# Weighting and summing both experts' rows by TensorE with diagonal matrices, in the last stage of a graph and mixture-of-experts kernel

## The chip, the cores and the metric

The kernel runs on one core of a Trainium2 chip. The metric is the device time of one execution in microseconds (us). TensorE is called PE, VectorE DVE, ScalarE ACT, GpSimd POOL, and SyncE SP.

## What is computed

The input x has 8 x 1024 rows (nodes, later tokens) of 128 numbers, and adj is an adjacency matrix of each of the 8 graphs. Cut to what matters:

```python
x = x + gnn(adj, layernorm(x))                  # maxima over neighbours, a linear layer, relu
n = layernorm(x)                                # called m in the kernel
topk_vals, topk_idx = top_k(n @ gate_w + gate_b, 2)
topk_w = softmax(topk_vals)
expert_out = relu(n @ w1[e] + b1[e]) @ w2[e] + b2[e]      # for the two chosen e of 16
moe = topk_w[0] * expert_out[first] + topk_w[1] * expert_out[second]
y = n + moe
out = x + (y - mean(y)) / sqrt(var(y) + 1e-5) * gamma + beta
```

Everything that the change touches lies in the last three lines: n, the two experts' rows of each token and their two weights are there, and y, its normalization and the final sum are to be made.

## The kernel before, in words

The 8192 tokens are 64 tiles of 128 (a token per partition), and four tiles make one of 16 groups. The program is four blocks, one behind the other, with a barrier of all engines between them: `maxima_and_tokens` (the graph layer, the gate and the sorting of tokens into queues by expert), `general_path` (left out at once with these inputs), `experts`, and `results`. All are written in a language in which each engine has its own list of instructions, in the order of the code, and the engines meet only at semaphores.

`experts` takes 144 tiles of 128 queued rows, two to a step, in 72 steps. A step loads the rows (SP), turns them (PE, L1988), copies the turned ones (ACT `keep_x`, L2029), multiplies by w1 (PE, L1998), applies bias and relu (ACT, L2037, four of them), multiplies by w2 (PE, L2008), adds b2 (DVE, L2079) and writes the rows to `chosen_rows` in DRAM by an indirect DMA (POOL, L1972). ACT's list holds `keep_x(k)` and then `relu(k - 1)`.

`results` takes the 16 groups one after the other. `got` is a ring of 5 groups for the fetched rows of both experts (two DMAs of 256 KB for a group), `y` a ring of 5 groups, and `sum_ps` a ring of 3 PSUM banks. For a group:

- SP fetches the rows for five groups ahead, once `y_ready` says that their place in the ring is free, and stores the finished group.
- ACT `weigh_first` (L2187) multiplies the first expert's rows by their weight into `partial`, four instructions of 128x128.
- PE adds `m_all` (L2173) and `partial` (L2175) in PSUM, by multiplications with the identity, 128x512 each.
- DVE `add_second` (L2226) adds the second expert's rows times their weight to that sum and writes y. Then DVE `statistics` (L2236) and `aggregate` (L2245) give mean and variance, ACT `deviation` (L2195) the square root, DVE `invert` (L2252) and `scales` (L2256) the factors, ACT `normalize` (L2200) applies them in place, and DVE `times_gamma` (L2262) and `add_x` (L2268) end the group. beta was added to x earlier.

DVE's list is a loop over k that works on three groups at once:

```python
for k in range(GROUPS + 2):
    if k < GROUPS: add_second(k)
    if 1 <= k < GROUPS + 1: invert(k - 1)
    if k < GROUPS: statistics(k)
    if 1 <= k < GROUPS + 1: scales(k - 1)
    if k < GROUPS: aggregate(k)
    if k >= 2: times_gamma(k - 2); add_x(k - 2)
```

ACT's loop is `weigh_first(k + 2)`, `deviation(k)`, `normalize(k - 1)`. A matmul of float32 stands in the trace as two records (and two weight loads), and each row of the timeline gives the number of records with its x.

Of the kernel before, what the change touches and what calls it, by code (L numbers as in the profile page):

```python
# [36 lines left out]
F32 = mybir.dt.float32  # L37
# [5 lines left out]
ALU = mybir.AluOpType  # L43
# [99 lines left out]
Y_RING = 5  # L143
STORE_LAG = 2
# [28 lines left out]
def build(nc, x, adj, adj_t, W, b, gate_w, gate_b, w1, b1, w2, b2, gamma, beta, small, priority, counting,  # L173
          marks, moe_small, gate_consts, nowhere_rows, out):
    with ExitStack() as ctx:
# [39 lines left out]
        experts(nc, nowhere, params, beta_sb, x_sb, const, tile_row, tile_expert, rows_in, chosen_rows)  # L215
        results(nc, gamma, const, out, x_sb, m_all, weight_all, chosen_rows, eps)
# [1693 lines left out]
def experts(nc, nowhere, params, beta_sb, x_sb, const, tile_row, tile_expert, rows_in, chosen_rows):  # L1910


    with ExitStack() as ctx:
# [108 lines left out]
        def _(act):  # L2022
# [17 lines left out]

            for k in range(MOE_STEPS + 1):
                if k < MOE_STEPS:
                    keep_x(k)
                if k >= 1:
                    relu(k - 1)
# [53 lines left out]
def results(nc, gamma, const, out, x_sb, m_all, weight_all, chosen_rows, eps):  # L2099

    with ExitStack() as ctx:  # L2101
# [9 lines left out]
        partial = sb("partial", [P, 3, GT, C])  # L2111
# [6 lines left out]
        sum_ps = [ctx.enter_context(nc.psum_tensor(f"sum_ps{k}", [P, GT, C], F32)) for k in range(3)]  # L2118
# [3 lines left out]
        first_ready = sem("first_ready")  # L2122
        partial_ready = sem("partial_ready")
# [42 lines left out]
        @block.tensor  # L2166
        def _(pe):
            t = nc.tensor
            for i in range(GROUPS):
                dst = sum_ps[i % 3][:]  # L2170
                if i >= 3:
                    pe.wait_ge(y_ready, i - 2)
                t.matmul(dst, ident, m_all[:, group_tiles(i), 0:C], start=True, stop=False)  # L2173
                pe.wait_ge(first_ready, i + 1)
                t.matmul(dst, ident, partial[:, i % 3, :, :], start=False,  # L2175
                         stop=True).then_inc(partial_ready, 1)

        @block.scalar
        def _(act):
            s = nc.scalar  # L2180

            def weigh_first(i):
                if i >= 3:
                    act.wait_ge(partial_ready, i - 2)
                act.wait_ge(fetched[i % FETCHES], 16 * 2 * (i // FETCHES + 1))
                for a in range(GT):
                    ins = s.activation(partial[:, i % 3, a, :], got[:, i % FETCHES, 0, a, :], ACT.Copy,  # L2187
                                       scale=weight_all[:, 0, i * GT + a:i * GT + a + 1])
                ins.then_inc(first_ready, 1)
# [122 lines left out]
```

## Time and profile before

| | |
|---|---|
| median of 3 runs | 1036.39 us (1034.47 to 1036.71) |
| profiled execution | 1037.94 us, its span 1035.8 us |
| PE, DVE, ACT, POOL busy | 820.0, 783.2, 557.4, 408.3 us |
| mean granted TensorE clock | 0.926 of full |
| `experts`, first to last instruction | 758.7 to 960.7 us |
| `results`, first to last instruction | 965.5 to 1033.2 us |

The span runs from the first to the last instruction of the trace; the profiled execution's own time lies 2.1 us above it. Times within the span are given from its start. A row of the timeline is: start, duration in us, engine, line, operation, output<-input, shapes, how many instructions are merged, and in brackets the idle time of the engine before it and what ended it. Instructions of one engine overlap by some 0.05 to 0.15 us, so the time an instruction takes up in its engine's list is read from start to start, not from its duration.

### The profile page before, as it was taken

The numbers are of one execution on the slowest core, as the hardware profiler recorded it, in microseconds if no ns is written. First come the engines' busy times: TensorE is split into PE (matmuls) and PEld (weight loads), VectorE is DVE, ScalarE is ACT, GpSimd is POOL, SyncE is SP. The second block draws the span as 40 slices with busy tenths as digits, with TensorE's granted clock in tenths as the row PEclk, the third lists the DMA queues.
The fourth block names the chain that finished last, engine by engine and source line by source line (L and its number), as shares of the span: only waits on it lengthen the run. The fifth ranks groups of instructions, "written<-read, shape, count | busy, mean of one in ns | idle before, by whom it ended". The sixth has DMA issues, their size and how long they took to land. (4 is left out here: it accounts for less than half of the span.)

```text
span 1035.8 us, 17162 instructions
## 1 busy us (share of the span) xinstructions
PE 820.0 (79%) x4909; PEld 472.7 (46%) x4909; DVE 783.2 (76%) x2008; ACT 557.4 (54%) x1273; POOL 408.3 (39%) x386
## 2 busy tenths in 40 slices
PE   4788899979999998999998799862048888887552
PEld 1333444434544544545444344452047787776110
DVE  4667889887789897879887878768137777765398
ACT  5564754744764762765863356432026565554486
POOL 0000000740003684123475057756617777777000
PEclk9999999989999998999998899985569999999697
DMA  6453222322123322322321011182113333332673
GB/s 210 155 170 115 88 76 82 102 64 82 62 62 102 100 82 67 85 100 62 105 70 35 21 31 46 49 247 72 54 46 102 106 103 103 104 97 82 183 214 101
DMA packets 97120, 99.36 MB, mean 96 GB/s; under 512 B 12857, under 2 KB 71362, under 8 KB 96898
## 3 DMA queue, kind: packets, MB, share of 16 engines
q1 hardware_dynamic: 81682, 70.22, 23.0%
q0 software_dynamic: 12480, 26.63, 8.2%
q10 hardware_dynamic: 2864, 1.39, 0.5%
q8 instruction: 42, 0.69, 0.3%
q14 instruction: 52, 0.43, 0.1%
HBM read 70.72 MB, written 27.48 MB: 95 GB/s over the span
## 5 line engine op out<-in xcount | busy, mean ns | idle before, releaser
L1282 DVE TENSOR_TENSOR best<-unit_ps,best 128x1024 f32<-128x1024 f32 x144 | 175.5, 1220 | 83.5 <-PE unit_ps L882 82.8
L1085 ACT ACTIVATE chain_ps<-chain_ps 128x512 f32<-128x512 f32 x288 | 163.1, 580 | 119.3 <-PE chain_ps L851 118.7
L749 POOL DMA_INDIRECT rows_in<-token_rows,slot x128 | 140.2, 1095 | 133.3 <-DVE slot L1488 97.0
L881 PE MATMUL unit_ps<-shared,parts 128*128 128x512 f16 x448 | 171.3, 382 | 6.0 <-DVE best L1282 3.0
L1972 POOL DMA_INDIRECT chosen_rows<-o_sb,target x144 | 144.6, 1004 | 69.1 <-issue 36.1
L882 PE MATMUL unit_ps<-shared,parts 128*128 128x512 f16 x448 | 170.9, 381 | 0.0
L736 POOL DMA_INDIRECT heavy_got<-scaled_table,heavy_nbr x100 | 118.4, 1184 | 98.9 <-DVE heavy_nbr L1363 69.6
L840 PE MATMUL chain_ps<-shared,parts 128*128 128x512 f16 x320 | 125.3, 392 | 4.5 <-ACT chain_ps L1085 3.1
L841 PE MATMUL chain_ps<-shared,parts 128*128 128x512 f16 x320 | 125.3, 392 | 0.0
L1040 ACT CAST shared<-rank_ps 128x512 f16<-128x512 f32 x120 | 70.8, 590 | 93.9 <-PE rank_ps L816 89.0
L2037 ACT ACTIVATE hT<-h_ps,params_at 128x128 f32<-128x128 f32 x288 | 82.4, 369 | 70.7 <-PE h_ps L1998 69.3
L1262 DVE TENSOR_SCALAR shared<-shared 128x4096 f16<-128x4096 f16 x96 | 117.1, 1228 | 0.6 <-ACT shared L1034 0.6
L849 PE MATMUL chain_ps<-shared,parts 128*128 128x512 f16 x288 | 112.8, 392 | 0.0
L851 PE MATMUL chain_ps<-shared,parts 128*128 128x512 f16 x288 | 112.2, 389 | 0.0
L722 POOL DMA_INDIRECT heavy_got<-in_adj,heavy_adj_row x4 | 4.3, 1084 | 250.6 <-DVE heavy_adj_row L1346 250.6
L2057 DVE COPY params_at<-shared 128x643 f32 x144 | 74.2, 517 | 36.6 <-DVE o_sb L2079 18.4
L1998 PE MATMUL h_ps<-xT,params_at 128*128 128x128 f32 x576 | 82.0, 286 | 18.4 <-issue 10.9
L1998 PEld LDWEIGHTS h_ps<-xT,params_at 128*128 128x128 f32 x576 | 71.4, 195 | 30.2 <-issue 21.8
L2008 PE MATMUL o_ps<-params_at,hT 128*128 128x128 f32 x576 | 76.8, 276 | 0.3 <-ACT hT L2037 0.3
L1988 PE MATMUL xT_ps<-const,x_in 128*128 128x128 f32 x144 | 29.6, 288 | 55.0 <-DMA x_in<-rows_in 53.6
L881 PEld LDWEIGHTS unit_ps<-shared,parts 128*128 128x128 f16 x448 | 44.4, 99 | 61.5 <-issue 6.2
L2008 PEld LDWEIGHTS o_ps<-params_at,hT 128*128 128x128 f32 x576 | 70.9, 194 | 0.5 <-ACT hT L2037 0.5
(206 smaller groups left out, 1313.9 us busy)
## 6 DMA issues: line engine op xcount, KB each, us to landing
adj_sb<-in_adj_t SPq DMA_DIRECT2D x31, 1024.0 KB, 5.3
x_in<-rows_in SPq DMA_DIRECT2D x144, 65.0 KB
got<-chosen_rows SPq DMA_DIRECT2D x31, 256.0 KB, 3.2
scaled_table<-n_next SPq DMA_DIRECT2D x8, 512.0 KB, 3.3
out<-y SPq DMA_DIRECT2D x16, 256.0 KB, 2.2
chosen_rows<-o_sb,target POOLq DMA_INDIRECT x144, 2.3
rows_in<-token_rows,slot POOLq DMA_INDIRECT x128, 2.4
shared<-in_L_ffn_w SPq DMA_DIRECT2D x1, 2048.0 KB, 8.7
```

The source lines that it names most:

```text
L736: pool.indirect_dma_start(out=got[:, k, :], out_offset=None, in_=tables[pair].rearrange("b r c -> (b r) c"), in_offset=bass.IndirectOffset ...
L749: pool.indirect_dma_start(out=rows_in, in_=m_all[:, q * GT + a, :], in_offset=None, out_offset=bass.IndirectOffsetOnAxis(ap=slot[:, q % SL ...
L840: t_.matmul(dst, parts[:, h, HI, run, :], m, start=(s == 0), stop=False, skip_group_check=True)
L841: ins = t_.matmul(dst, parts[:, h, LO, run, :], m, start=False, stop=(s == STEPS), skip_group_check=True)
L881: t_.matmul(dst, parts[:, h, HI, run, :], m, start=(run == runs[0]), stop=False)
L882: ins = t_.matmul(dst, parts[:, h, LO, run, :], m, start=False, stop=(run == runs[-1]))
L1085: s_.activation(chain_ps[:, bank, :], chain_ps[:, bank, :], ACT.Relu).then_inc(relued, 1)
L1262: v.tensor_scalar(mask[:, rank % MASK_RING, :, :], code[:, q % CODE_RING, :, :], HIT + rank + 1, None, ALU.is_equal).then_inc(mask_made, 1)
L1282: v.tensor_tensor(mine, unit_ps[n % 2][:], mine, ALU.max).then_inc(unit_used, 1)
L1972: pool.indirect_dma_start(out=chosen_rows, in_=o_sb[:, slot, u, :], in_offset=None, out_offset=bass.IndirectOffsetOnAxis(ap=target[:, slot ...
L1998: ins = t.matmul(h_ps[k % 2][:, f, u, :], at[:, k % AT_RING, u, W1_AT + f * P:W1_AT + (f + 1) * P], xT[:, k % 2, u, :], start=True, stop=True)
L2008: ins = t.matmul(o_ps[k % 2][:, u, :], hT[:, k % 2, f, u, :], at[:, k % AT_RING, u, W2_AT + f * C:W2_AT + (f + 1) * C], start=(f == 0), st ...
```

## The change

The sum n + w0 r0 + w1 r1 is made by PE alone. A multiplication of rows by a diagonal matrix of their weights weighs them, so for each tile two diagonal matrices are made, and PE accumulates three products in one PSUM bank: the identity with `m_all` (one of 128x512 for a group, as before) and, for each of the four tiles, the first diagonal with the first expert's rows and the second diagonal with the second's (128x128 each).

- The 64 first diagonals are made by ACT in `experts`, one in each of the first 64 steps, between `keep_x(k)` and `relu(k - 1)`.
- The 64 second diagonals are made by DVE at the start of `results`, all ahead of its loop, into the memory of the experts' weights, which is free by then.
- `weigh_first` (ACT), `add_second` (DVE) and the matmul with `partial` (PE) go, and `partial` with them.
- `sum_ps` has 6 banks. `statistics` and `normalize` read PSUM; `normalize` writes y into SBUF and takes over the wait for the stores of the y ring. PE waits for `z_ready` of six groups before, for the fetched rows and for the second diagonals, and raises `y_ready`.
- In DVE's loop `statistics(k)` comes first, then `invert(k - 1)` and `scales(k - 1)` next to each other, then `aggregate(k)`.

```diff
@@ constants @@
+SUMS = 6
@@ build @@
+        first_diagonals = sb("first_diagonals", [P, TILES, P])
+        second_diagonals = shared[:, 0:2 * TILES * P].bitcast(F32).rearrange("p (t i) -> p t i", t=TILES)
...
@@ -2038,9 +2043,14 @@
                                            bias=at[:, k % AT_RING, u, B1_AT + f:B1_AT + f + 1])
                 ins.then_inc(relu_ready, 1)
 
+            def first_diagonal(t):
+                s.activation(first_diagonals[:, t, :], ident, ACT.Copy, scale=weight_all[:, 0, t:t + 1])
+
             for k in range(MOE_STEPS + 1):
                 if k < MOE_STEPS:
                     keep_x(k)
+                if k < TILES:
+                    first_diagonal(k)
                 if k >= 1:
                     relu(k - 1)
 
@@ -2108,19 +2118,17 @@
         ident = const[:, 0:P]
         gamma_sb = sb("gamma_sb", [P, C])
         got = sb("got2", [P, FETCHES, 2, GT, C])
-        partial = sb("partial", [P, 3, GT, C])
         y = sb("y", [P, Y_RING, GT, C])
         st = sb("st2", [P, GT, 6])
         mv = sb("mv2", [P, 2, GT, 2])
         sd = sb("sd2", [P, 2, GT])
         rs = sb("rs2", [P, 2, GT])
         shift = sb("shift", [P, 2, GT])
-        sum_ps = [ctx.enter_context(nc.psum_tensor(f"sum_ps{k}", [P, GT, C], F32)) for k in range(3)]
+        sum_ps = [ctx.enter_context(nc.psum_tensor(f"sum_ps{k}", [P, GT, C], F32)) for k in range(SUMS)]
 
         gamma_in = sem("gamma_in")
         fetched = [sem(f"fetched{k}") for k in range(FETCHES)]
-        first_ready = sem("first_ready")
-        partial_ready = sem("partial_ready")
+        diagonals_made = sem("second_diagonals_made")
         y_ready = sem("y_ready")
         halves_ready = sem("halves_ready")
         y_stats = sem("y_stats")
@@ -2167,26 +2175,23 @@
         def _(pe):
             t = nc.tensor
             for i in range(GROUPS):
-                dst = sum_ps[i % 3][:]
-                if i >= 3:
-                    pe.wait_ge(y_ready, i - 2)
-                t.matmul(dst, ident, m_all[:, group_tiles(i), 0:C], start=True, stop=False)
-                pe.wait_ge(first_ready, i + 1)
-                t.matmul(dst, ident, partial[:, i % 3, :, :], start=False,
-                         stop=True).then_inc(partial_ready, 1)
+                dst = sum_ps[i % SUMS]
+                if i >= SUMS:
+                    pe.wait_ge(z_ready, i - SUMS + 1)
+                t.matmul(dst[:], ident, m_all[:, group_tiles(i), 0:C], start=True, stop=False)
+                pe.wait_ge(fetched[i % FETCHES], 16 * 2 * (i // FETCHES + 1))
+                pe.wait_ge(diagonals_made, i + 1)
+                for a in range(GT):
+                    tile = i * GT + a
+                    t.matmul(dst[:, a, :], first_diagonals[:, tile, :], got[:, i % FETCHES, 0, a, :], start=False,
+                             stop=False)
+                    ins = t.matmul(dst[:, a, :], second_diagonals[:, tile, :], got[:, i % FETCHES, 1, a, :],
+                                   start=False, stop=(a == GT - 1))
+                ins.then_inc(y_ready, 1)
 
         @block.scalar
         def _(act):
             s = nc.scalar
-
-            def weigh_first(i):
-                if i >= 3:
-                    act.wait_ge(partial_ready, i - 2)
-                act.wait_ge(fetched[i % FETCHES], 16 * 2 * (i // FETCHES + 1))
-                for a in range(GT):
-                    ins = s.activation(partial[:, i % 3, a, :], got[:, i % FETCHES, 0, a, :], ACT.Copy,
-                                       scale=weight_all[:, 0, i * GT + a:i * GT + a + 1])
-                ins.then_inc(first_ready, 1)
 
             def deviation(i):
                 act.wait_ge(y_stats, i + 1)
@@ -2196,18 +2201,16 @@
 
             def normalize(i):
                 act.wait_ge(scales_ready, i + 1)
+                if i >= Y_RING:
+                    act.wait_ge(out_stored[i % Y_RING], 16 * (i // Y_RING))
                 for a in range(GT):
-                    ins = s.activation(y[:, i % Y_RING, a, :], y[:, i % Y_RING, a, :], ACT.Identity,
+                    ins = s.activation(y[:, i % Y_RING, a, :], sum_ps[i % SUMS][:, a, :], ACT.Identity,
                                        scale=rs[:, i % 2, a:a + 1], bias=shift[:, i % 2, a:a + 1])
                 ins.then_inc(z_ready, 1)
 
             fetch(act, 0, 1)
             act.dma_start(gamma_sb[:], gamma.partition_broadcast(P)).then_inc(gamma_in, 16)
-            weigh_first(0)
-            weigh_first(1)
             for k in range(GROUPS + 1):
-                if k + 2 < GROUPS:
-                    weigh_first(k + 2)
                 if k < GROUPS:
                     deviation(k)
                 if k >= 1:
@@ -2217,23 +2220,18 @@
         def _(dve):
             v = nc.vector
 
-            def add_second(i):
-                if i >= Y_RING:
-                    dve.wait_ge(out_stored[i % Y_RING], 16 * (i // Y_RING))
-                dve.wait_ge(fetched[i % FETCHES], 16 * 2 * (i // FETCHES + 1))
-                dve.wait_ge(partial_ready, i + 1)
-                for a in range(GT):
-                    ins = v.scalar_tensor_tensor(y[:, i % Y_RING, a, :], got[:, i % FETCHES, 1, a, :],
-                                                 weight_all[:, 1, i * GT + a:i * GT + a + 1], sum_ps[i % 3][:, a, :],
-                                                 ALU.mult, ALU.add)
-                ins.then_inc(y_ready, 1)
+            def make_diagonals(i):
+                for tile in range(i * GT, (i + 1) * GT):
+                    ins = v.tensor_scalar(second_diagonals[:, tile, :], ident, weight_all[:, 1, tile:tile + 1], None,
+                                          ALU.mult)
+                ins.then_inc(diagonals_made, 1)
 
             def statistics(i):
                 dve.wait_ge(y_ready, i + 1)
                 if i > 0:
                     dve.wait_ge(y_stats, i)
                 for a in range(GT):
-                    ins = v.bn_stats(st[:, a, :], y[:, i % Y_RING, a, :])
+                    ins = v.bn_stats(st[:, a, :], sum_ps[i % SUMS][:, a, :])
                 ins.then_inc(halves_ready, 1)
 
             def aggregate(i):
@@ -2267,21 +2265,19 @@
                 dve.wait_ge(zg_ready, i + 1)
                 v.tensor_tensor(mine, mine, x_sb[:, group_tiles(i), :], ALU.add).then_inc(res_ready, 1)
 
+            for i in range(GROUPS):
+                make_diagonals(i)
             dve.wait_ge(gamma_in, 16)
             for k in range(GROUPS + 2):
                 if k < GROUPS:
-                    add_second(k)
+                    statistics(k)
                 if 1 <= k < GROUPS + 1:
                     invert(k - 1)
-                if k < GROUPS:
-                    statistics(k)
-                if 1 <= k < GROUPS + 1:
                     scales(k - 1)
                 if k < GROUPS:
                     aggregate(k)
                 if k >= 2:
                     times_gamma(k - 2)
-                if k >= 2:
                     add_x(k - 2)
 
 
```

How it moves the lists. DVE in `results`, one turn of the loop before (y is the group's result, sum_ps the PSUM sum, st, mv, rs and shift the statistics and factors):

```order
L2226 SCALAR_TENSOR_TENSOR y<-got,weight_all,sum_ps 128x128 x4
L2252 RECIPROCAL rs<-sd 128x4
L2236 BN_STATS st<-y 128x6 x4
L2256 SCALAR_TENSOR_TENSOR shift<-mv,rs 128x4
L2245 BN_AGGR mv<-st 128x2 x4
L2262 TENSOR_TENSOR y<-y,gamma_sb 128x512
L2268 TENSOR_TENSOR y<-y,x_sb 128x512
```

DVE, one turn of the loop now, and the first row of the next:

```order
L2234 BN_STATS st<-sum_ps 128x6 x4
L2250 RECIPROCAL rs<-sd 128x4
L2254 SCALAR_TENSOR_TENSOR shift<-mv,rs 128x4
L2243 BN_AGGR mv<-st 128x2 x4
L2260 TENSOR_TENSOR y<-y,gamma_sb 128x512
L2266 TENSOR_TENSOR y<-y,x_sb 128x512
L2234 BN_STATS st<-sum_ps 128x6 x4
```

`add_second` is gone, the statistics read `sum_ps`, and RECIPROCAL and the scales' instruction, which the statistics kept apart, are neighbours.

DVE, from the last block's end to the loop's first turn, now (`const` holds the identity, `shared` the second diagonals):

```order
L1918 UNCONDITIONAL_BRANCH
L2219 UNCONDITIONAL_BRANCH
L2225 TENSOR_SCALAR shared<-const,weight_all 128x128 x64
L2234 BN_STATS st<-sum_ps 128x6 x4
L2243 BN_AGGR mv<-st 128x2 x4
```

The 64 TENSOR_SCALAR stand ahead of the first statistics; before, the loop began at once.

PE in `results` now, the end of one group and the start of the next (`got` are the fetched rows, `token_rows` is m_all):

```order
L2186 MATMUL sum_ps<-got,first_diagonals 128x128
L2188 MATMUL sum_ps<-got,shared 128x128
L2186 MATMUL sum_ps<-got,first_diagonals 128x128
L2188 MATMUL sum_ps<-got,shared 128x128
L2181 MATMUL sum_ps<-token_rows,const 128x512
L2186 MATMUL sum_ps<-got,first_diagonals 128x128
```

Of a group's two wide matmuls (L2173 and L2175 before) one is left, and eight narrow ones, each with weights of its own, took the other's place.

## Rows read from the trace of the kernel before

**Rows 1.** Windows: length; PE, PEld, DVE, ACT, POOL busy (instructions); clock; DMA share; GB/s.

```profile
981.00:1019.00 38.00, 21.83 (x44) 7.45 (x44) 37.62 (x164) 32.07 (x97) 0.00 (x0) 1.00 0.66 193
```

**Rows 2.** Waits in `results`: us in total, times, longest.

```profile
DVE y L2226 <- PE sum_ps L2175: 19.1, 2, 18.7
```

**Rows 3.** Timeline, DVE, one turn of the loop in `results`.

```profile
1000.34 1.11 DVE L2226 SCALAR_TENSOR_TENSOR y<-got,weight_all,sum_ps 128x128 f32<-128x128 f32 x4
1001.37 0.17 DVE L2252 RECIPROCAL rs<-sd 128x4 f32<-128x4 f32 x1
1001.49 0.87 DVE L2236 BATCH_NORM_STATS2 st<-y 128x6 f32<-128x128 f32 x4
1002.28 0.14 DVE L2256 SCALAR_TENSOR_TENSOR shift<-mv,rs 128x4 f32<-128x4 f32 x1
1002.39 0.38 DVE L2245 BATCH_NORM_AGGREGATE mv<-st 128x2 f32<-128x6 f32 x4
1002.69 0.66 DVE L2262 TENSOR_TENSOR y<-y,gamma_sb 128x512 f32<-128x512 f32 x1
...
1003.99 0.60 DVE L2226 SCALAR_TENSOR_TENSOR y<-got,weight_all,sum_ps 128x128 f32<-128x128 f32 x2
```

**Rows 4.** Timeline, ACT and DVE, the end of `results`.

```profile
1028.40 0.30 ACT L2195 ACTIVATE sd<-mv,eps 128x4 f32<-128x4 f32 x1 [1.82 <-DVE mv L2245]
...
1029.58 0.17 DVE L2252 RECIPROCAL rs<-sd 128x4 f32<-128x4 f32 x1
1029.79 0.16 DVE L2256 SCALAR_TENSOR_TENSOR shift<-mv,rs 128x4 f32<-128x4 f32 x1
...
1032.53 0.69 DVE L2268 TENSOR_TENSOR y<-y,x_sb 128x512 f32<-128x512 f32 x1
```

**Rows 5.** Groups by line and shape: x count | busy us, mean ns | idle before.

```profile
L2226 DVE SCALAR_TENSOR_TENSOR y<-got,weight_all,sum_ps 128x128 f32<-128x128 f32 x64 | 17.8, 341 | 19.1 <-PE sum_ps L2175 19.1
...
L2268 DVE TENSOR_TENSOR y<-y,x_sb 128x512 f32<-128x512 f32 x16 | 11.1, 692 | 0.6
...
L1407 DVE SCALAR_TENSOR_TENSOR x_sb<-rank_ps,x_sb 128x512 f32<-128x512 f32 x12 | 8.2, 687 | 0.1
...
L1371 DVE TENSOR_TENSOR heavy_got<-heavy_got 128x128 f32<-128x128 f32 x4 | 1.2, 292 | 0.1
...
L1376 DVE TENSOR_SCALAR heavy_most<-heavy_got,heavy_floor 128x128 f32<-128x128 f32 x4 | 1.1, 284 | 0.1
...
L1335 DVE TENSOR_SCALAR heavy_chosen_T<-mark,heavy_place 128x128 f16<-128x128 f16 x64 | 11.6, 249 | 0.0
...
L2187 ACT ACTIVATE partial<-got,weight_all 128x128 f32<-128x128 f32 x64 | 20.2, 387 | 18.9 <-DMA got<-chosen_rows 18.9
...
L2200 ACT ACTIVATE y<-y,shift,rs 128x128 f32<-128x128 f32 x64 | 26.0, 478 | 0.0
```

**Rows 6.** Timeline, PE, two wide float32 matmuls of `results`, back to back.

```profile
975.74 1.02 PE L2173 MATMUL sum_ps<-token_rows,const 128*128 128x512 f32 x2
976.60 1.02 PE L2175 MATMUL sum_ps<-partial,const 128*128 128x512 f32 x2
```

**Rows 7.** Timeline, PE in `experts`, at half clock and at full clock.

```profile
767.37 1.91 PE L1998 MATMUL h_ps<-xT,params_at 128*128 128x128 f32 x8
...
932.35 1.13 PE L1998 MATMUL h_ps<-xT,params_at 128*128 128x128 f32 x8
933.32 1.06 PE L2008 MATMUL o_ps<-params_at,hT 128*128 128x128 f32 x8
934.21 0.38 PE L1988 MATMUL xT_ps<-const,x_in 128*128 128x128 f32 x2
934.72 1.13 PE L1998 MATMUL h_ps<-xT,params_at 128*128 128x128 f32 x8
```

**Rows 8.** Group by line: the weight loads of those matmuls.

```profile
L1998 PEld LDWEIGHTS h_ps<-xT,params_at 128*128 128x128 f32 x576 | 71.4, 195 | 30.2 <-issue 21.8
```

**Rows 9.** Timeline and windows (columns as in rows 1), the first groups of `results`.

```profile
969.61 1.28 ACT L2187 ACTIVATE partial<-got,weight_all 128x128 f32<-128x128 f32 x4 [16.82 <-DMA got<-chosen_rows]
...
971.00:975.00 4.00, 4.00 (x5) 1.73 (x6) 1.80 (x8) 2.04 (x7) 0.00 (x0) 0.50 1.09 323
```

**Rows 10.** Timeline, ACT in `experts`: a usual step and a narrow one.

```profile
933.52 1.15 ACT L2037 ACTIVATE hT<-h_ps,params_at 128x128 f32<-128x128 f32 x4 [0.90 <-PE h_ps L1998]
...
949.37 1.14 ACT L2037 ACTIVATE hT<-h_ps,params_at 128x128 f32<-128x128 f32 x4 [0.52 <-PE h_ps L1998]
```

More of the change, by code:

```diff
@@ L214, in build @@
                      past_semaphores, gap, run, grid, nobody, weight_all, tile_row, tile_expert, rows_in, eps)
-        experts(nc, nowhere, params, beta_sb, x_sb, const, tile_row, tile_expert, rows_in, chosen_rows)
-        results(nc, gamma, const, out, x_sb, m_all, weight_all, chosen_rows, eps)
+        first_diagonals = sb("first_diagonals", [P, TILES, P])
+        second_diagonals = shared[:, 0:2 * TILES * P].bitcast(F32).rearrange("p (t i) -> p t i", t=TILES)
+        experts(nc, nowhere, params, beta_sb, x_sb, const, weight_all, first_diagonals, tile_row, tile_expert, rows_in,
+                chosen_rows)
+        results(nc, gamma, const, out, x_sb, m_all, weight_all, first_diagonals, second_diagonals, chosen_rows, eps)
     return nc
@@ L1907, in _, with experts @@
                            weight_all, tile_row, tile_expert)
-def experts(nc, nowhere, params, beta_sb, x_sb, const, tile_row, tile_expert, rows_in, chosen_rows):
+def experts(nc, nowhere, params, beta_sb, x_sb, const, weight_all, first_diagonals, tile_row, tile_expert, rows_in,
+            chosen_rows):
     with ExitStack() as ctx:
@@ L2096, in _, with results @@
                     add_bias(k - 2)
-def results(nc, gamma, const, out, x_sb, m_all, weight_all, chosen_rows, eps):
+def results(nc, gamma, const, out, x_sb, m_all, weight_all, first_diagonals, second_diagonals, chosen_rows, eps):
     with ExitStack() as ctx:
```

## The prediction

> **What bounds the kernel now.** Both edits end in the last stage, so I read that stage first. In its steady part, 38 us long, DVE is busy for 37.62, ACT for 32.07, PE for 21.83 us, and the DMA engines have a share of 0.66 [rows 1]. The waits confirm it: DVE waits for the sum twice in all, 18.7 us before the first group and 0.4 before the second [rows 2]. From there DVE's own list sets the pace: one turn of the loop takes 1000.34 to 1003.99, 3.65 us [rows 3]. A microsecond less in that list is a microsecond less for each group, until another engine is as slow.
>
> **The turn on DVE.** Read from start to start [rows 3]: `add_second` 1.03, invert 0.12, statistics 0.79, scales 0.11, aggregate 0.30, times gamma and add x together 1.30.
> - `add_second` goes: -1.03.
> - invert and scales become neighbours, and scales waits for invert's result. At the end of the kernel they already are neighbours, 1029.58 and 1029.79 [rows 4]: 0.21 where 0.12 stood: +0.09.
> - statistics read PSUM instead of SBUF. The trace has no such row. The nearest are `add_second` itself, which reads PSUM and takes a scalar of each partition, 341 ns, and a TENSOR_TENSOR of the same size from SBUF, 292 [rows 5]. The 50 ns between them are PSUM's or the scalar's. At 128x512 two rows differ in PSUM alone, with no such scalar: L1407 reads PSUM and takes 687, L2268 from SBUF 692 [rows 5]. So I give the 50 ns to the scalar and take 0. Bounds for an instruction: -0.01 us, the difference of the wide rows, and +0.06, the pace of `add_second`, 1.03 / 4 = 0.26, less that of statistics, 0.79 / 4 = 0.20.
>
> Sum: 3.65 - 1.03 + 0.09 = 2.71 us a turn.
>
> Here the Trainium skill speaks against the change: in "VectorE: DVE Perf Modes", the section on the TRN2 errata, the fixed part of a VectorE instruction is 58 cycles from SBUF and 120 from PSUM. By it, as an estimate, each statistics instruction costs 65 ns more and a turn comes to 2.97 us. No row here shows statistics on PSUM, so both stay possible.
>
> **The second diagonals** are new work on DVE, ahead of everything: 64 TENSOR_SCALAR of 128x128. L1376 has this form in float32 and takes 284 ns, with only four of it in the trace. The half-precision form, L1335, comes in sixteen runs of four: 11.6 us busy, so 0.725 a run, which is three paces and one duration of 0.249: a pace of 0.16, 0.09 less than the duration [rows 5]. The same for L1376 gives 0.20. 64 x 0.20 = 12.8 us; bounds 0.16 (10.2 us) and 0.284, with no overlap (18.2 us). The block starts at 965.5, so DVE is ready at 978.3. About 4 us of this lie beside the first fetch, which ACT sees at 969.61 [rows 9].
>
> **PE's turn.** A wide pair of records takes 975.74 to 976.60, 0.86 us [rows 6]. Eight records of 128x128 take 0.97 (932.35 to 933.32) or 0.89 (933.32 to 934.21), and a whole step of `experts`, 18 records with all its borders and waits, 2.37 (932.35 to 934.72) [rows 7]. So a record costs 0.111 at best, 0.121 in the first form and 0.132 all in. The change adds 16 of them a group, in the very form of L1998: own weights each time. 0.86 + 16 x 0.132 = 2.97 us; at best 2.64. The upper bound takes the border from turning to L1998, 0.51 us for two records that need 0.24 (934.21 to 934.72), twice a group: 0.86 + 16 x 0.121 + 0.54 = 3.34. I take 2.97, since it holds borders as the new code has them. Before, PE had 1.7 us of work for each 3.65; now it has work all the time.
>
> **The first groups.** PE has the rows of group 0 at 969.6 and runs at half clock; the granted clock was 0.50 from 971 to 975, with PE busy all that time [rows 9]. I leave it there until 975. Eight records at half clock have a duration of 1.91 [rows 7] and take up some 1.8, so sixteen take 3.6 and the first sum stands at 973.2. The next wide pair takes 1.7, the rest at full clock 2.1: group 1 at 977.0, and from there group k at 977.0 + 2.97 (k - 1), group 15 at 1018.6. The fetches have brought five groups by then, at 323 GB/s [rows 9].
> DVE: turn 0 from 978.3, turn 1 from 979.6, turn 2 from 981.2 (turns without gamma and x: 1.3 and 1.5 us). Turn 2 waits some 0.4 us for ACT's first normalize, which follows aggregate(1), and turn 3 starts at 984.3. At 2.71 a turn DVE would start turn 15 at 1016.8. PE's last sum is later, 1018.6; PE overtakes as the bound near group 9. The two engines stand almost level.
>
> **ACT.** `weigh_first` goes (387 ns each), normalize (478 ns) stays, from PSUM [rows 5]: at most 4 x 0.478 and 0.3 a group, 2.2 us, hidden below 2.7. The table load for the square root stands ahead of ACT's first wait and is hidden under the diagonals. The first diagonals cost 387 ns each by L2187, the same operation. They stand where ACT sits idle for 0.90 us in a usual step and for 0.52 in a narrow one, waiting for PE [rows 10]. I cost them at nothing. Were that gap gone, 64 x 0.387 = 24.8 us would lie open.
>
> **SP and DMA.** Fetch i+5 now waits for PE's `y_ready(i)`, which comes earlier than DVE's did, but stands in SP's list behind the store of i-3; it is issued about when DVE starts turn i, five turns before PE wants it. 786 KB a group (three DMAs of 256 KB) in 2.97 us are 265 GB/s, below the 323 seen. normalize's wait for the y ring is for a store issued four turns earlier. Nothing for any of these.
>
> **The end.** From the last square root to the last instruction ACT and DVE do what they did: 1028.40 to 1032.53 + 0.69 = 1033.22, 4.82 us [rows 4]. From the last y_ready to that square root: 0.03 + 0.79 + 0.21 + 0.11 + 0.38 + 0.04 = 1.56. So 1018.6 + 1.56 + 4.82 = 1025.0, where 1033.2 stood: **-8.2 us**. With DVE as the bound all through: 1016.8 + 1.53 + 4.82 = 1023.2, -10.0. The profiled execution took 1037.94 us, 1.5 above the median of the runs; it would come to 1029.7. From the median, 1036.4 - 8.2 = 1028.2 us.
>
> **The rivals.**
> 1. *Weight loads come to stand open* (slower). The place is PE's narrow matmuls: a load takes 0.195 us [rows 8], and if it is no longer hidden under the matmul before it, a record costs 0.107 (a quarter of 0.43) + 0.195, a group 0.86 + 16 x 0.30 = 5.7 us, and the last sum comes 38 us later: 1066 us. It decides from the point where PE needs (1033.2 - 4.8 - 1.6 - 977.0) / 14 = 3.56 us a group; up to there the kernel is not slower. For it: 16 narrow loads instead of 2 before wide matmuls. Against it: 8 records with 8 loads take 0.89 to 0.97 us [rows 7]. 0.06.
> 2. *ACT's diagonals reach the path in `experts`* (slower): all of them, 24.8 - 8.2, 1053 us; a quarter of them, 6.2 - 8.2, 1034. Against it: the gap of 0.52 us and more [rows 10]. 0.04.
> 3. *DVE is dearer than taken*: statistics at the upper bound (64 x 0.06 = 3.8 us), or diagonals that don't overlap (5.4 us). From the bound by DVE, -10.0, that gives -6.2 or -4.6: 1030.2 or 1031.8. For it: `add_second` at 341 ns. Against it: the wide rows, 687 with PSUM and 692 without [rows 5]. 0.17. The skill's rule above leads to the first of these.
> 4. *PE's borders cost more*, 3.1 to 3.34 us a group: the last sum comes 1.8 to 5.2 us later, 1030 to 1033.4. For it: the border of 0.51 us. Against it: the two others in a step cost 0.08 or nothing. 0.17.
> 5. *Nothing comes of it*, since fetches and stores set the pace: 12.6 MB in the stage, at the 193 GB/s of now 65 us, no gain; 1036. Against it: the same engines moved 323 GB/s [rows 9], and DVE waits for nobody now. 0.02.
>
> **How the numbers follow.** The forecast, PE and DVE level at 2.7 to 3.0 us a group, has 0.54; its own ends are -8.2 and, with DVE as the bound and diagonals at 0.16, -12.6. A measurement of this kernel can tell about 0.2%, 2 us, from no change. Faster by more than that: the forecast, rival 3 and nearly all of rival 4: 0.87. Within it: 0.04. Slower: 0.09, from rivals 1 and 2. The range goes from 1024.0 (-12.4) to 1033.5, the dear end of rival 4, and leaves rivals 1, 2 and 5 out.
>
> **What the profile of the changed kernel would show.** If right: 64 TENSOR_SCALAR from 965.5 to about 978; BATCH_NORM_STATS of some 280 ns reading sum_ps; DVE's turn 2.7 us where it doesn't wait, with short waits for PE from the middle of the stage; PE's group 2.97 us, its narrow records 0.11 to 0.13 us apart, clock 1.00; ACT's idle time before relu shorter by 0.3 to 0.4 us a step, and `experts` as long as before. Wrong if PE needs over 3.56 us a group, or `experts` gets longer, or statistics take 340 ns, or PE waits for fetches while the DMA share is at 1.0.

## The result, and the profile after

| | before | changed |
|---|---|---|
| median of the runs made side by side | 1036.55 us (6 runs, 1034.47 to 1039.05) | 1026.22 us (6 runs, 1025.32 to 1030.49) |
| profiled execution, its own time | 1037.94 us | 1026.32 us |
| its span, granted clock | 1035.8 us, 0.926 | 1024.2 us, 0.929 |
| stage `results`, first matmul to last add of x | 67.67 us | 56.97 us |

The changed kernel is faster: ratio 0.9904, 95% interval 0.9882 to 0.9925. The forecast was 1028.2 us. Of the 11.6 us between the two spans, 10.7 lie in the stage `results`. In the runs below I compare that stage's length, since the length of `experts` scatters between executions (from DVE's first copy to the stage's first matmul 205.0 to 207.8 us over the thirteen traces, with no regard to the edits).

DVE's timeline after: its start in the stage, and one turn of the loop. Columns: start, us, engine, line, what, [idle before <- releaser].

```profile
964.64 12.63 DVE L2225 TENSOR_SCALAR shared<-const,weight_all 128x128 f32<-128x128 f32 x64 [11.76 <-PEq L1918]
977.19 0.88 DVE L2234 BATCH_NORM_STATS2 st<-sum_ps 128x6 f32<-128x128 f32 x4
...
999.34 0.88 DVE L2234 BATCH_NORM_STATS2 st<-sum_ps 128x6 f32<-128x128 f32 x4
1000.14 0.16 DVE L2250 RECIPROCAL rs<-sd 128x4 f32<-128x4 f32 x1
1000.33 0.16 DVE L2254 SCALAR_TENSOR_TENSOR shift<-mv,rs 128x4 f32<-128x4 f32 x1
1000.44 0.38 DVE L2243 BATCH_NORM_AGGREGATE mv<-st 128x2 f32<-128x6 f32 x4
1000.74 0.66 DVE L2260 TENSOR_TENSOR y<-y,gamma_sb 128x512 f32<-128x512 f32 x1
1001.43 0.69 DVE L2266 TENSOR_TENSOR y<-y,x_sb 128x512 f32<-128x512 f32 x1
1002.04 0.88 DVE L2234 BATCH_NORM_STATS2 st<-sum_ps 128x6 f32<-128x128 f32 x4
```

This answers to [rows 3]: `add_second` is gone, invert and scales are neighbours at 0.19 us, and the turn takes 1002.04 - 999.34 = 2.70 us where it took 3.65. No row carries a bracket, so DVE has no idle time here that the profile would put down to another engine. The 64 diagonals take 977.19 - 964.64 = 12.55 us.

PE's timeline after: one group, and the start of the next (the x2 at the narrow lines are the two records of one matmul).

```profile
981.10 1.02 PE L2181 MATMUL sum_ps<-token_rows,const 128*128 128x512 f32 x2
981.96 0.38 PE L2186 MATMUL sum_ps<-got,first_diagonals 128*128 128x128 f32 x2
982.18 0.39 PE L2188 MATMUL sum_ps<-got,shared 128*128 128x128 f32 x2
982.41 0.39 PE L2186 MATMUL sum_ps<-got,first_diagonals 128*128 128x128 f32 x2
...
983.52 0.39 PE L2188 MATMUL sum_ps<-got,shared 128*128 128x128 f32 x2
983.75 1.02 PE L2181 MATMUL sum_ps<-token_rows,const 128*128 128x512 f32 x2
```

The group takes 983.75 - 981.10 = 2.65 us: 0.86 for the wide pair [rows 6], and narrow records 0.111 us apart. The next wide pair stands 0.23 behind the last narrow matmul, the same step as between narrow ones, so the border costs nothing.

Groups by line and shape after, for [rows 5] (count | busy, mean ns | idle before), and the waits of the stage, for [rows 2] (in total, times, longest):

```profile
L2207 ACT ACTIVATE y<-sum_ps,shift,rs 128x128 f32<-128x128 f32 x64 | 23.7, 450 | 0.0
...
L2234 DVE BATCH_NORM_STATS2 st<-sum_ps 128x6 f32<-128x128 f32 x64 | 14.1, 283 | 0.2
L2225 DVE TENSOR_SCALAR shared<-const,weight_all 128x128 f32<-128x128 f32 x64 | 12.6, 278 | 11.8 <-PEq L1918 11.8
```

```profile
ACT sd L2200 <- DVE mv L2243: 26.2, 15, 11.6
...
PE sum_ps L2186 <- DMA got<-chosen_rows: 2.0, 1, 2.0
DVE y L2260 <- ACT y L2207: 0.3, 2, 0.2
```

There is no wait of statistics for PE at all, and PE waits for a fetch once. ACT waits for DVE's aggregate in 15 of 16 groups.

Windows after, for [rows 1, 9] (length; PE, PEld, DVE, ACT, POOL busy; clock; DMA share; GB/s):

```profile
973.00:974.00 1.00, 1.00 (x3) 0.39 (x2) 1.00 (x6) 0.00 (x0) 0.00 (x0) 0.50 1.12 334
974.00:975.00 1.00, 1.00 (x10) 1.00 (x9) 1.00 (x6) 0.00 (x0) 0.00 (x0) 0.95 1.12 333
975.00:1010.00 35.00, 35.00 (x242) 28.77 (x242) 33.79 (x162) 19.85 (x60) 0.00 (x0) 1.00 0.82 240
```

The clock column gives the granted clock as a share of full: 0.50 is 1.2 GHz and 1.00 is 2.4 GHz. PE and DVE both look full here. That PE is not the bound, the waits tell and the busy time doesn't. Two sums are ready when DVE starts its statistics. From then on PE stays ahead by less than one turn of DVE: its last narrow matmul starts at 1012.62, 2.9 us before DVE's last statistics (1015.54).

One part of the change was not run by itself, the six banks of `sum_ps`. The trace lets it be estimated: PE began the wide product of group 3 at 978.46, and normalize of group 0 took from 980.28 to 981.77. By this estimate, PE would have stood still for those 3.3 us with a ring of three.

### The profile page after: what moved, and what is told of

Same layout as the page of the kernel before. It is cut to its first block and busy times, and to the rows that moved or that the text cites. A ratio compares the mean times of both kernels' runs of the same rounds, so it can differ in the third digit from the quotient of the medians.

```text
span 1024.2 us, 17609 instructions
## 1 busy us (share of the span) xinstructions
PE 832.2 (81%) x5133; PEld 499.1 (49%) x5133; DVE 779.9 (76%) x2008; ACT 555.2 (54%) x1273; POOL 409.5 (40%) x386
## 5 line engine op out<-in xcount | busy, mean ns | idle before, releaser
L2042 ACT ACTIVATE hT<-h_ps,params_at 128x128 f32<-128x128 f32 x288 | 82.4, 369 | 52.4 <-PE h_ps L2003 51.2
L2067 DVE COPY params_at<-shared 128x643 f32 x144 | 74.3, 519 | 36.2 <-DVE o_sb L2089 18.6
## 6 DMA issues: line engine op xcount, KB each, us to landing
adj_sb<-in_adj_t SPq DMA_DIRECT2D x31, 1024.0 KB, 5.3
```

## The experiments

Where there is one run only, I compare the stage in its trace, first matmul to last add of x: 67.67 us before, and 56.97 for the changed kernel in both of its traces.

**1. Is it PE or DVE that bounds the changed kernel?** In `e1_few_second` four second diagonals serve all groups.

```diff
-                for tile in range(i * GT, (i + 1) * GT):
+                for tile in range(GT):
...
-            for i in range(GROUPS):
-                make_diagonals(i)
+            make_diagonals(0)
```

> DVE makes only the second diagonals of group 0, 4 instead of 64, and PE uses these four for all groups (so the second experts' rows get wrong weights). The last stage, from PE's first matmul to the end of the last add, took 57.0 us in the changed kernel. Theory: DVE's list is the bound by little, PE's 2.65 us a group is next. Taking 60 x 0.197 = 11.8 us from DVE then gives only what lies between the two: PE's last sum stood at 1013.0, and 1.56 + 4.82 us follow, 1019.4, so the stage takes about 54.8 us (-2.2), and DVE waits for PE in nearly every turn. Rival: the diagonals lie on the path with their whole length, 45.2 us. Second rival: PE follows DVE anyway and nothing is gained, 57.0.

DVE's timeline in that run:

```profile
973.08 0.89 DVE L2234 BATCH_NORM_STATS2 st<-sum_ps 128x6 f32<-128x128 f32 x4 [6.90 <-PE sum_ps L2188]
...
976.35 0.89 DVE L2234 BATCH_NORM_STATS2 st<-sum_ps 128x6 f32<-128x128 f32 x4 [1.97 <-PE sum_ps L2188]
...
978.99 0.89 DVE L2234 BATCH_NORM_STATS2 st<-sum_ps 128x6 f32<-128x128 f32 x4 [1.19 <-PE sum_ps L2188]
...
981.71 0.88 DVE L2234 BATCH_NORM_STATS2 st<-sum_ps 128x6 f32<-128x128 f32 x4
...
984.40 0.88 DVE L2234 BATCH_NORM_STATS2 st<-sum_ps 128x6 f32<-128x128 f32 x4
```

Stage 54.87 us (1024.89 us, one run). The size came as expected, the way to it did not: DVE waits for PE three times, 10.1 us in all, and from 978.99 on runs at its own 2.70 us. 12.55 us of diagonals were worth only 2.1, since PE's first sums come no earlier. After that PE, at 2.65 a group, keeps up even with a DVE that starts at once. That the size came out although DVE did not wait in nearly every turn is luck: with 2.65 and 2.70 us a group, the stage is nearly as long whichever of the two sets the pace. The answer is that the two are almost level, with DVE as the bound once PE's first sums are there.

**2. How much PE work does the turn bear?** `e2_pe_more` repeats one narrow matmul of each pair, so that PE needs about the 3.56 us at which, by the first rival, nothing would be left.

```diff
+                    t.matmul(dst[:, a, :], first_diagonals[:, tile, :], got[:, i % FETCHES, 0, a, :], start=False,
+                             stop=False)
```

> The changed kernel, with the first expert's product of each tile made twice, so four narrow matmuls more a group (the first experts' rows count double). Theory: a narrow float32 matmul costs PE 0.223 us whatever it adds, its weight load hidden: a group 2.65 + 0.89 = 3.54 us, PE is the bound, the last sum about 1027, the stage 68 to 69.5 us, the kernel within 0.3% of the one before the change (ratio 0.998 to 1.004), since the break-even was worked out as 3.56 us. Rival: DVE's list is the bound and PE has room, the stage stays at 57 (0.990). Rival: more loads come to stand open, a group above 4 us, stage over 75.

Timelines of PE, and below it of DVE, in that run, one group each (its line numbers are 2 higher behind L2186):

```profile
1000.26 1.02 PE L2181 MATMUL sum_ps<-token_rows,const 128*128 128x512 f32 x2
...
1003.79 1.02 PE L2181 MATMUL sum_ps<-token_rows,const 128*128 128x512 f32 x2
```

```profile
1000.46 0.89 DVE L2236 BATCH_NORM_STATS2 st<-sum_ps 128x6 f32<-128x128 f32 x4 [0.75 <-PE sum_ps L2190]
...
1004.00 0.89 DVE L2236 BATCH_NORM_STATS2 st<-sum_ps 128x6 f32<-128x128 f32 x4 [0.74 <-PE sum_ps L2190]
```

The group is 3.53 us, so a narrow matmul more costs (3.53 - 2.65) / 4 = 0.22 us, weight loads still hidden. Now the bracket is there in nearly every turn: 14 waits, 9.8 us. Stage 67.69 us against 67.67 before; 1036.85 us, ratio to the kernel before 1.0003 (0.9987 to 1.0018). The break-even of the first rival is right: at 3.53 us a group PE takes the whole gain back.

**3. Which of the two experts carries the gain?** `e3_first_alone` sums only the first on PE; `add_second` and all else are as in the kernel before. `e4_second_alone` leaves the first weighed by ACT as before. Both edits are shown against the changed kernel.

```diff
-                    t.matmul(dst[:, a, :], first_diagonals[:, tile, :], got[:, i % FETCHES, 0, a, :], start=False,
-                             stop=False)
-                    ins = t.matmul(dst[:, a, :], second_diagonals[:, tile, :], got[:, i % FETCHES, 1, a, :],
+                    ins = t.matmul(dst[:, a, :], first_diagonals[:, i * GT + a, :], got[:, i % FETCHES, 0, a, :],
                                    start=False, stop=(a == GT - 1))
-                ins.then_inc(y_ready, 1)
+                ins.then_inc(partial_ready, 1)
...
+            def add_second(i):
```

> Only the first expert by diagonals: the kernel before, where ACT makes the first diagonals in experts and PE multiplies with them instead of with the identity and ACT's weighted rows; DVE's add_second stays. Theory: DVE's list of 3.65 us a turn is the bound, so taking ACT's 1.26 us a group away gives only the start, where ACT and a wide matmul stood ahead of the first sum: the stage 66.5 us against 67.7 before, the kernel at 0.998 to 1.000. Rival: the relief of ACT is what makes the change faster, stage 57 to 60.

```diff
+                pe.wait_ge(first_ready, i + 1)
+                t.matmul(dst[:], ident, partial[:, i % 3, :, :], start=False, stop=False)
...
-                    t.matmul(dst[:, a, :], first_diagonals[:, tile, :], got[:, i % FETCHES, 0, a, :], start=False,
-                             stop=False)
...
+            def weigh_first(i):
```

> Only the second expert by diagonals: the changed kernel, but ACT weighs the first rows as before, and PE adds them by a second wide matmul with the identity; no first diagonals. DVE's list is the same as in the changed kernel, 2.70 us a turn. Theory: ACT becomes the bound with 1.26 + 0.20 + 1.40 = 2.86 us a group (normalize from PSUM), the stage about 59 us (+2). If only DVE counts, 57.0. PE has 1.72 + 0.89 = 2.61 us a group and does not bound. experts is as long as in both kernels, 206 to 207 us from its first DVE copy to PE's first matmul of the last stage; if the first diagonals there cost time, it is shorter here than in the changed kernel.

The first alone: stage 66.59, -1.1 us. DVE's turn stays, and it begins 6.1 us after the stage's start (973.69 - 967.58) where it began after 7.6 (973.16 - 965.55, the row below), of which a wait of 0.9 us for the second sum takes back a part; 1036.12 us, ratio 0.9983 (0.9966 to 1.0000), which is not told apart from nothing. DVE's first row of the loop in the kernel before:

```profile
973.16 1.12 DVE L2226 SCALAR_TENSOR_TENSOR y<-got,weight_all,sum_ps 128x128 f32<-128x128 f32 x4 [18.70 <-PE sum_ps L2175]
```

The second alone: stage 57.46, -10.2 us (1026.54 us, one run), that is all but 0.5 us of what both give. ACT's timeline in that run, for why the 0.5 are there:

```profile
995.01 1.36 ACT L2197 ACTIVATE partial<-got,weight_all 128x128 f32<-128x128 f32 x4
996.18 0.38 ACT L2205 ACTIVATE sd<-mv,eps 128x4 f32<-128x4 f32 x1
996.37 1.58 ACT L2212 ACTIVATE y<-sum_ps,shift,rs 128x128 f32<-128x128 f32 x4
997.74 1.08 ACT L2197 ACTIVATE partial<-got,weight_all 128x128 f32<-128x128 f32 x3
```

ACT's turn is 997.74 - 995.01 = 2.73 us, without a gap, just over DVE's 2.70. The forecast was 2.86 and a stage of 59: ACT's list was priced too high. So the first diagonals, 64 instructions in `experts`, only keep ACT from becoming the bound by 0.03 to 0.04 us a group, which over the stage makes the 0.5.

**4. Are ACT's diagonals in `experts` free?** `e5_act_twice` makes each twice, the second into a spare buffer.

```diff
+                    s.activation(spare[:, k % 4, :], ident, ACT.Copy, scale=weight_all[:, 0, k:k + 1])
```

> The changed kernel, where ACT makes each first diagonal twice in experts, the second time into a spare buffer, so 64 more of ACT's instructions of 0.29 us each between the copy of the turned rows and relu. Theory: they lie in ACT's idle time, 0.5 to 0.7 us a step in the changed kernel, experts stays at 205 to 207 us from DVE's first copy to PE's first matmul of the last stage, the kernel as fast as the changed one. Rival: ACT's time there is on the path, experts 64 x 0.29 = 18.6 us longer; in part, where a step is narrow (idle 0.22), 1 to 3 us longer.

`experts` took 207.75 us, 1.4 more than in the changed kernel, above the expected band and within the 1 to 3 us of the rival by which a part is paid. But `e9_split_alone` and `e11_best24`, whose `experts` is that of the changed kernel, took 207.79 and 207.38. So the 18.6 us of the whole price are ruled out, and a small price can't be told from scatter by one run. The stage is 56.97, the time 1025.06 us (one run). ACT's timeline in `experts`, of the changed kernel and then of this one:

```profile
857.51 0.37 ACT L2034 COPY xT<-xT_ps 128x256 f32<-128x256 f32 x1
857.78 0.41 ACT L2047 ACTIVATE first_diagonals<-const,weight_all 128x128 f32<-128x128 f32 x1
858.78 1.15 ACT L2042 ACTIVATE hT<-h_ps,params_at 128x128 f32<-128x128 f32 x4 [0.59 <-PE h_ps L2003]
```

```profile
858.75 0.40 ACT L2048 ACTIVATE first_diagonals<-const,weight_all 128x128 f32<-128x128 f32 x1
859.06 0.39 ACT L2055 ACTIVATE spare<-const,weight_all 128x128 f32<-128x128 f32 x1
859.68 0.62 ACT L2043 ACTIVATE hT<-h_ps,params_at 128x128 f32<-128x128 f32 x2 [0.24 <-PE h_ps L2004]
```

The idle time before relu goes from 0.90 [rows 10] to some 0.6 and then to 0.24, and is not used up in these steps. ACT's waits for h_ps come to 69.3 us in all before, 51.2 after and 33.7 here: some 18 us each time, 0.28 for each of 64 diagonals.

**5. If DVE's list is the bound, what shortens it?** Three edits one by one. `e6_loop_order` moves invert ahead of statistics, so that scales no longer follows its result at once. `e9_split_alone` gives every fourth second diagonal to ACT, which waits there anyway. `e10_ahead_alone` sends PE's wide product two groups ahead, into its waiting time for the first fetch.

```diff
+                if 1 <= k < GROUPS + 1:
+                    invert(k - 1)
                 if k < GROUPS:
                     statistics(k)
                 if 1 <= k < GROUPS + 1:
-                    invert(k - 1)
                     scales(k - 1)
```

> The changed kernel with one thing of DVE's loop undone: invert(k - 1) ahead of statistics(k) and scales(k - 1) behind it, as before the change, so that scales need not wait for invert's result. Theory: DVE's list is the bound, and each of the 15 turns gets shorter by 0.21 - 0.12 = 0.09 us: a turn 2.61, the stage 55.6 us against 57.0. PE with 2.65 us a group then becomes the bound near the end, but its last sum, 1013.0, lets the stage end at 54.7 at the earliest. Rival: invert now waits for ACT's square root at the turn's start and the stage gets longer.

```diff
-                for tile in range(i * GT, (i + 1) * GT):
+                for tile in range(i * GT, (i + 1) * GT - 1):
...
+            for i in range(GROUPS):
+                tile = (i + 1) * GT - 1
+                s.activation(second_diagonals[:, tile, :], ident, ACT.Copy,
+                             scale=weight_all[:, 1, tile:tile + 1]).then_inc(last_made, 1)
```

> The changed kernel with one edit: ACT makes 16 of the 64 second diagonals. DVE is then ready 9.5 us after the stage's start instead of 12.6, 3.1 earlier. Theory: PE's first sums come 8 to 14 us after the start, at half clock, so DVE now waits for them: PE's third sum stood 13.8 us after the start, and from there DVE needs 13 more turns of 2.70 and its tail, so only 1.6 to 2.0 us of the 3.1 are gained, the stage 55.0 to 55.4 us. Rival: PE's start does not matter and the stage takes 53.9.

```diff
+            add_m(0)
+            add_m(1)
             for i in range(GROUPS):
+                if i + 2 < GROUPS:
+                    add_m(i + 2)
```

> The changed kernel with one edit: PE makes its wide product two groups ahead. Theory: PE's sums come 4 us earlier, with the clock rising earlier as in the run of all three edits, but DVE is busy with its diagonals until 12.6 us after the start and sets the pace after them: nothing gained, the stage 57.0 us. Rival: an earlier PE is worth something by itself, 54 to 56 us.

The order: stage 55.61 as expected (1024.43 us, one run). DVE's timeline there:

```profile
1003.45 0.17 DVE L2250 RECIPROCAL rs<-sd 128x4 f32<-128x4 f32 x1
1003.53 0.86 DVE L2234 BATCH_NORM_STATS2 st<-sum_ps 128x6 f32<-128x128 f32 x4
1004.31 0.15 DVE L2254 SCALAR_TENSOR_TENSOR shift<-mv,rs 128x4 f32<-128x4 f32 x1
...
1006.03 0.17 DVE L2250 RECIPROCAL rs<-sd 128x4 f32<-128x4 f32 x1
```

The turn is 2.58: the saving is 0.12 a turn and not the 0.09 expected, of which two early waits of invert for the square root (0.7 us) take a part back. The split: 55.14, as expected (1023.83 us, one run). DVE is ready 3.1 us earlier and the stage is 1.8 shorter, since DVE now waits twice for PE's sums, 1.5 us in all.

The wide product ahead is a miss: 57.55, 0.6 us longer than the changed kernel (1026.23 us, one run). PE's and DVE's timelines:

```profile
978.26 0.39 PE L2194 MATMUL sum_ps<-got,shared 128*128 128x128 f32 x2
981.07 1.67 PE L2180 MATMUL sum_ps<-token_rows,const 128*128 128x512 f32 x2 [2.42 <-ACT y L2213]
982.53 0.64 PE L2192 MATMUL sum_ps<-got,first_diagonals 128*128 128x128 f32 x2
...
985.66 0.89 DVE L2240 BATCH_NORM_STATS2 st<-sum_ps 128x6 f32<-128x128 f32 x4 [0.50 <-PE sum_ps L2194]
```

Two groups ahead, the wide product of group 6 stands in PE's list before the narrow ones of group 4, and waits for the first of the six buffers, until ACT's normalize(0). Group 4 needs no buffer but is queued behind it: 2.42 us. PE stands idle meanwhile, and the granted clock, 1.00 until 981, is 0.50 in 982 to 984, so group 4 is slow besides, its narrow matmuls 0.43 apart instead of 0.22, and DVE waits 0.50 for it.

**6. Together.** `e7_best` has all three; `e8_changed_again` is the changed kernel once more on the same chip as `e7_best`; `e11_best24`, on another chip, gives ACT 24 diagonals instead of 16. Between chips only the ratios and the stages can be compared.

> The changed kernel with three edits: the loop order of the run before; ACT makes the second diagonal of each group's last tile (16 of 64) in its idle time at the start of the stage; PE makes its wide product two groups ahead, so that it has three of them to do while it waits for the first rows. Theory: DVE is ready after 48 x 0.197 = 9.5 us instead of 12.6, its turns take 2.61; PE's 2.65 us a group is the bound, its first sums come 1 to 2 us earlier, by the wide products that are done already and by a clock that rises earlier since PE is not idle: the stage 53 us (57.0 before these edits, -4), the kernel at a ratio of 0.986 to 0.988. If PE's earlier start gives nothing, 54.7. Rival: the three wide products delay the first rows' sum by a microsecond, and the stage stays at 55 or more.

> The changed kernel itself, for the comparison on the same chip: a ratio of 0.989 to 0.992 to the kernel before, the last stage 57.0 us, experts 205 to 207.

```diff
-                for tile in range(i * GT, (i + 1) * GT - 1):
+                for tile in range(i * GT, (i + 1) * GT - (1 if i < 8 else 2)):
```

> All three edits, with 24 instead of 16 of the second diagonals made by ACT. Theory: DVE has 40 x 0.197 = 7.9 us of diagonals, 1.6 less, but its turn 0 then waits for ACT's first square root, since ACT needs 24 x 0.30 and 1.3 for its table until 8.9 us after the start plus 1.0, and PE's sums are close ahead: a gain of 0.5 to 1.5 us, the stage 51.0 to 52.0 against 52.5, the ratio 0.983 to 0.987.

| | median (runs) | ratio to before, 95% | stage |
|---|---|---|---|
| `e8_changed_again` | 1025.13 (6) | 0.9874 (0.9849 to 0.9899) | 56.97 |
| `e7_best` | 1021.70 (5) | 0.9843 (0.9817 to 0.9870) | 52.46 |
| `e11_best24` | 1021.30 (5) | 0.9844 (0.9821 to 0.9867) | 52.97 |

DVE's timeline, and a window, of `e7_best`:

```profile
962.52 9.50 DVE L2237 TENSOR_SCALAR shared<-const,weight_all 128x128 f32<-128x128 f32 x48 [11.10 <-PEq L1918]
971.92 0.89 DVE L2246 BATCH_NORM_STATS2 st<-sum_ps 128x6 f32<-128x128 f32 x4
...
973.59 0.18 DVE L2262 RECIPROCAL rs<-sd 128x4 f32<-128x4 f32 x1 [0.36 <-ACT sd L2208]
```

```profile
966.00:967.00 1.00, 1.00 (x5) 0.52 (x4) 1.00 (x6) 1.00 (x4) 0.00 (x0) 1.00 0.68 174
```

Alone the three gave -1.4, -1.8 and +0.6 us, together -4.5. In size the 4.5 us are the 1.4 of the order and the whole 3.1 by which the split lets DVE start earlier: DVE, ready at 971.92, waits for no sum. PE has work from the stage's start, and the clock is 1.00 from 966, 3.5 us after that start, where it rose 9.4 us after it in the changed kernel. ACT's first normalize also comes earlier, so PE does not stand at the ring's end. That the wide product ahead is what made the sums early enough is likely, but there is no run of order and split without it, and what the early clock did for it is open. The intervals of `e7_best` and `e8_changed_again` overlap a little; the medians lie 3.4 us apart, the stages 4.5, so the better version is likely but not shown by its times alone. With 24 diagonals by ACT the expected further gain did not come: the stage is 0.5 us longer than in `e7_best`. In that execution the clock was 0.50 until 970 (0.62 in 970 to 971), and DVE waited 1.0 us for sums and 1.0 for the square root at the start. DVE's timeline after these waits:

```profile
980.35 0.89 DVE L2247 BATCH_NORM_STATS2 st<-sum_ps 128x6 f32<-128x128 f32 x4
...
982.99 0.89 DVE L2247 BATCH_NORM_STATS2 st<-sum_ps 128x6 f32<-128x128 f32 x4
```

The last narrow matmul of the group starts at 982.57 in that trace and takes 0.39 us, and the statistics start 0.03 us after its end. The turn is 2.64 us, which is PE's group and not the 2.58 of DVE's own list. The wait in each turn, some 0.06 us, is too short for a bracket. So PE is the bound from the third turn on for most of the stage, and diagonals taken from DVE can no longer pay. How much of the 0.5 us the late clock adds, one trace doesn't tell.

## Why the prediction was right in the main and wrong in one term

- **DVE's list sets the pace**: held before the change. After it, the prediction had it only up to about group 9; it held through the whole stage. Turn 2.71 predicted, 2.70 measured.
- **PE's group, the term that was mis-sized**: 2.97 us predicted, 2.65 measured, which is the bound named as "at best 2.64". The step that failed is the price of 0.132 us a record, taken from a whole step of `experts` with its borders [rows 7] on the ground that the new code has borders too. It has, but these borders are between matmuls that wait for nothing. The border in the step that was read was a wait for ACT: its relu ended at 933.52 + 1.15 = 934.67 [rows 10], and PE's matmul began at 934.72 [rows 7]. With this term fell "PE overtakes as the bound near group 9", PE's last sum at 1018.6, 53.1 us after the stage's start (1013.0 measured, 48.4 after it), and short waits for PE from the middle of the stage. The forecast of -8.2 us was added up over PE's sums and so went by the wrong bound. By the prediction's other figure, DVE as the bound all through, the stage was to be 10.0 us shorter; it is 10.7.
- **The other 0.7 us**: from the stage's start to the last statistics 50.91 us (1015.54 - 964.63) against 51.3. In it are diagonals at 12.55 against 12.8, and a wait for the first normalize of 0.17 against 0.4. The tail, last square root to end, took 4.55 against 4.82, as the eight last normalize instructions take 2.89 us from PSUM, where they took 3.17 in place in SBUF.
- **The first groups**: the first sum was put 7.7 us after the stage's start and came after 7.8 (972.4), and the second after 11.4 (975.59 + 0.39), where 11.5 was predicted. The half clock held until 974, 9.4 us after the stage's start, where 9.5 was taken.
- **Statistics from PSUM** (rival 3): the extra cost was taken at 0. Measured are 283 ns against 280 from SBUF, and 0.20 us from one to the next as from SBUF [rows 3]. The Trainium skill, "VectorE: DVE Perf Modes", in the section on the TRN2 errata, gives PSUM 62 cycles more of fixed cost; by an estimate from it the turn would be 2.97 us. Here it is 2.70, and the measurement decides. The other half of rival 3, diagonals that don't overlap, falls with the 12.55 us.
- **Weight loads** (rival 1) stay hidden: narrow records 0.111 apart, loads of 0.20 us under them. **PE's borders** (rival 4) cost nothing. **ACT's diagonals** (rival 2) show no price beyond the scatter of `experts`, even doubled; one takes 0.28 us of ACT's idle time, and not the 0.387 that its duration gave. **Fetches** (rival 5): DMA share 0.82 at 240 GB/s, one wait for a fetch; none of it on the path, since two sums are ready before DVE is.
- **The time**: -8.2 forecast; -10.3 between the medians. The range, 1024.0 to 1033.5, held it. The stage itself was missed by more than the medians show, 59.5 us forecast and 57.0 measured.

## What to carry to other kernels

Moving work from a vector engine that is the bound to an idle TensorE pays by what leaves the bound's list, less what the bound has to do first to make it possible, until TensorE's own turn is as long. Here 0.95 us left each turn, but DVE, busy with the diagonals, begins its loop 12.55 us after the stage's start, where it began after 7.61. Price a matmul by a row in which it waits for nobody: a step that is full of waits for others gives them as borders that the new place may not have. And in a list that is worked off in order, look at what stands behind each instruction that is issued early: a product sent ahead had to wait for a buffer and held back work that needed none.

## What the runs showed of the hardware

- A float32 matmul of 128x128 with its own weights costs 0.223 us of PE (2 records of 0.111), through 128 of them in turn and with 4 more a group in `e2_pe_more`; wide and narrow ones follow each other without a loss.
- ACT's normalize takes 450 ns from PSUM, where it took 478 in place in SBUF [rows 5]; DVE's statistics are as fast from either, 283 and 280 ns.
- A reciprocal and the instruction that needs it cost 0.30 us as neighbours (1000.14 to 1000.44) and 0.20 with other work between (in `e6_loop_order` 0.08 at 1003.45 and 0.12 at 1004.31, each from its start to the next one's).
- When the granted clock of the stage goes from 0.50 to 1.00 differs by more than the edits explain. In the changed kernel PE has its first matmul at 964.63 and stands idle from 966.7 to 968.7, and the clock is 0.50 in 973 to 974 and 0.95 in 974 to 975, 9.4 us after the start. In `e6_loop_order`, with the same list on PE, from 964.10 on, it is 1.00 already in 971 to 972. In `e7_best` PE is busy from 962.51 on and the clock is 0.59 in 965 to 966; in `e11_best24`, with the same list on PE, from 964.86 on, it is 0.62 only in 970 to 971. What sets it within this spread stays open.
